# Post-norm layer with linear attention and a quantised feed-forward net: the down product as seven block products, in two parts between column blocks of gate and up

**Profiler page.** One profiled execution on the slowest core, in us unless ns is written; L12 is line 12 of the kernel. 1 busy time (PEld: TensorE's weight loads), 2 busy tenths in 40 slices (PEclk: granted clock), 3 DMA queues, 4 the chain that ended last, 5 costly groups with the idle time before them and its releaser, 6 DMA issues.

```text
span 1991.6 us, 40301 instructions; the slowest of 8 cores (1959.9 to 1991.6 us)
## 1 busy us (share of the span) xinstructions
PE 1876.2 (94%) x14818; PEld 1031.2 (52%) x14882; DVE 1208.6 (61%) x1836; ACT 945.1 (47%) x1261; POOL 385.4 (19%) x476
## 2 busy tenths in 40 slices
PE   4799999999998978999999999999999999999997
PEld 4577776766666633444444444444444444444443
DVE  0366665776876757976556556556556556556553
ACT  1466666566665633335335344434444444344340
POOL 2011121332221136401111111112112112111110
PEclk9899999999998989999999999999999999999999
DMA  9978897677776634264463573663653654644636
GB/s 143 221 247 274 257 276 211 181 239 224 218 192 191 202 91 127 48 158 108 136 151 103 150 148 87 168 135 88 163 136 93 159 131 108 162 119 116 148 87 178
DMA packets 260193, 317.38 MB, mean 159 GB/s; under 512 B 176928, under 2 KB 201632, under 8 KB 255904
## 3 DMA queue, kind: packets, MB, share of 16 engines
q1 hardware_dynamic: 210720, 193.14, 37.2%
q0 software_dynamic: 49280, 121.65, 23.6%
HBM read 251.82 MB, written 37.75 MB: 145 GB/s over the span
## 4 chain that ended last, share of the span: by engine, by line
PE 85%; DMA 7%; DVE 3%; issue 2%; ACT 1%; POOL 1%; another core or an unknown queue 0%; SPq 0%; DVEq 0%; POOLq 0%; ACTq 0%
PE pb L793 24%; PE pb L885 15%; PE pb L609 11%; PE pS L793 7%; PE pb L622 4%; PE pb L723 4%; PE pb L733 3%; PE pD L885 3%; PE pS L885 3%; PE pD L793 2%; DMA wk_sb<-wk 2%; DMA p0in<-wu 1%; PE pb L656 1%; PE pb L852 1%; DMA p0in<-wd 1%
## 5 line engine op out<-in xcount | busy, mean ns | idle before, releaser
L885 PE MATMUL pb<-ring,hqT 128*128 128x512 fp8e4 x1408 | 390.9, 379 | 0.0
L542 POOL TENSOR_TENSOR ht<-ht,hq 128x512 f32<-128x512 f32 x112 | 141.7, 1265 | 476.5 <-ACT hq L1448 476.5
L793 PE MATMUL pb<-wgs,xA 128*128 128x512 fp8e4 x896 | 230.0, 379 | 0.0
L885 PEld LDWEIGHTS pb<-ring,hqT 128*128 128x128 f16 x1408 | 137.7, 98 | 166.9 <-issue 3.1
L1469 ACT ACTIVATE ht<-ht,cons,qm 128x1024 f32<-128x1024 f32 x128 | 148.6, 1231 | 95.4 <-DVE qm L1165 88.9
L1110 DVE TENSOR_TENSOR ht<-pb,ht 128x512 f32<-128x512 f32 x128 | 88.4, 691 | 149.0 <-ACT ht L1429 98.8
L609 PE MATMUL pb<-xTb,wq_sb 128*128 128x128 bf16 x2048 | 131.9, 230 | 46.2 <-DMA wq_sb<-wq 23.2
L793 PE MATMUL pb<-wus,xS 128*128 128x512 fp8e4 x672 | 172.5, 379 | 0.0
L1429 ACT ACTIVATE ht<-pb,cons,xsc 128x512 f32<-128x512 f32 x128 | 99.4, 777 | 144.4 <-PE pb L793 103.3
L1173 DVE TENSOR_SCALAR hq<-ht 128x1024 f16<-128x1024 f32 x128 | 87.3, 693 | 123.0 <-DMA hqT<-hq 89.6
L1145 DVE TENSOR_REDUCE amp<-ht 128x1 f32<-128x1024 f32 x128 | 154.9, 1210 | 1.8
(11 more groups left out here) (151 smaller groups left out, 3084.4 us busy)
## 6 DMA issues: line engine op xcount, KB each, us to landing
ring<-w_hbm SPq DMA_DIRECT2D x128, 512.0 KB, 4.3
x_c<-x SPq DMA_DIRECT2D x32, 512.0 KB, 7.7
s_hbm<-x_c SPq DMA_DIRECT2D x32, 512.0 KB, 6.1
p0in<-wd POOLq DMA_DIRECT2D x32, 512.0 KB, 6.4
p0in<-wg POOLq DMA_DIRECT2D x32, 512.0 KB, 6.6
p0in<-wu POOLq DMA_DIRECT2D x32, 512.0 KB, 6.7
s1x<-s_hbm SPq DMA_DIRECT2D x32, 512.0 KB, 3.7
r2t<-s_hbm SPq DMA_DIRECT2D x32, 512.0 KB, 5.5
```

The lines of the kernel that those rows point to most:

```text
L542: eng.tensor_tensor(hsl, hsl, gsc[p % 2], ALU.mult).then_inc(p_m1, 1)
L793: mm = eng.matmul(bank[:], xo[:, x0 + ic * 128:x0 + (ic + 1) * 128], wsb[:, w0 + ic * step:w0 + ic * step + 512], start=first and ic == 0, ...
L885: mm = eng.matmul(bk[r][:], hqT[k][:, kt * 128:(kt + 1) * 128], ring[l % 4][:, wo_:wo_ + 512], start=(kt == 0), stop=(kt == 31))
```

**Starting point.**

| what | before |
| --- | --- |
| median of 3 runs | 1983.36 us (1982.15 to 1983.75) |
| profiled execution | 1993.09 us, span of its slowest core 1991.6 us |
| granted TensorE clock of that core | 0.983 |
| busy, share of the span: PE / DVE / ACT / POOL | 94% / 61% / 47% / 19% |
| DMA queues: hardware / software | 37.2% / 23.6% of 16 engines' span |
| chain that ended last, by engine | PE 85%, DMA 7%, DVE 3% |

**Computes.**

```python
def _act_quant(x):                      # per row, to integers of -128..127
    scale = 127.0 / clip(max(abs(x), axis=-1), 1e-05)
    return clip(round(x * scale), -128, 127) / scale
def _weight_quant(w):                   # to -1, 0, 1
    scale = 1.0 / clip(mean(abs(w)), 1e-05)
    return clip(round(w * scale), -1, 1) / scale
def _bitlinear(x, w):
    return einsum('bsi,oi->bso', _act_quant(x), _weight_quant(w))

x = layernorm(x + attention(x, W_q, W_k, W_v, W_o))
h = silu(_bitlinear(x, w_gate)) * _bitlinear(x, w_up)     # 4096 wide
x = layernorm(x + _bitlinear(h, w_down))                  # 1024 wide
```

**Modification.** For pairs 4 to 14 the down product is made as seven block products of 8 matmuls for each half (part) of the inner dimension, 112 matmuls for a pair in place of 128; the other pairs keep 128. In every pair from 2 on, part 0 of the down product of pair n-1 stands after column block 3 of pair n, and part 1 after block 7. Seven combined weight blocks need sums of weight blocks: GpSimd makes them in pairs 2 to 4, and keeps them in HBM. The scaling, rounding and turning of h of pair n-1 moves into blocks 0 to 2 of pair n. hq has two buffers in place of four, and GpSimd's gsc one in place of two. set_of(p) chooses the PSUM set.

```diff
+def y_is_seven(m):
+    return MW <= m < NP - 1          # MW = 4
+def set_of(p):
+    return p % 2 if p < 4 else (p + 1) % 2
...
-        hq = [E2(nc.sbuf_tensor(f"hq{i}", [C, 1024], F16)) for i in range(4)]
+        hq = [E2(nc.sbuf_tensor(f"hq{i}", [C, 1024], F16)) for i in range(2)]
+        yS = E2(nc.sbuf_tensor("yS", [128, D], F16))
+        gsc = E2(nc.sbuf_tensor("gsc", [C, 512], F32))
... TensorE
+            def y_product(m, part, i, bank, lhs, first):
+                w = y_piece(m, part, i)
+                for t in range(8):
+                    mm = eng.matmul(bank[:], lhs[:, t * 128:(t + 1) * 128],
+                                    w[:, t * 512:(t + 1) * 512], start=first and t == 0,
+                                    stop=t == 7, skip_group_check=True)
+                mm.then_inc(t_dr, 1)
+            def down_seven(m, part, n, p):
...
+                y_product(m, part, 0, bk["a"], hT(0, j), True)
+                p4(n, p)
+                e.wait_ge(v_yS, 4 * z + 1)
+                y_product(m, part, 1, bk["e"], yS, True)
+                p3(n, p)
+                e.wait_ge(s_ya, z + 1)
+                y_product(m, part, 2, bk["a"], hT(0, j + 1), False)
+                e.wait_ge(v_yS, 4 * z + 3)
+                y_product(m, part, 3, bk["b"], yS, False)
+                if p == 3:
+                    p1(n, 4)
+                elif n + 1 < NP:
+                    p1(n + 1, 0)
+                e.wait_ge(s_yc, z + 1)
+                y_product(m, part, 4, bk["b"], hT(1, j), False)
+                e.wait_ge(v_yS, 4 * z + 4)
+                y_product(m, part, 5, bk["c"], hT(0, j + 1), False)
+            def down_seven_end(m, part):
+                e.wait_ge(v_dn, DNFIRST[m, part] + 4 - part)
+                y_product(m, part, 6, SETS[part]["b"], hT(1, 2 * part + 1), False)
...
                 for p in range(8):
-                    p1(n, p)
+                    if not (p == 0 and y_is_seven(m - 1) or p == 4 and y_is_seven(m)):
+                        p1(n, p)
+                    e.wait_ge(v_S, 4 * (n - NPL) + 4)
                     p5(n, p)
+                    if p == 0 and y_is_seven(m - 1):
+                        down_seven_end(m - 1, 1)
+                    if p == 4 and y_is_seven(m):
+                        down_seven_end(m, 0)
-                    if p > 0:
+                    if p not in (0, 4):
                         p4(n, p - 1)
                     p6(n, p)
                     p2_(n, p)
-                    if p > 0:
+                    if p not in (0, 4):
                         p3(n, p - 1)
                     p7(n, p)
-                down(n - 1, n)
+                    if p in (3, 7) and y_is_seven(m):
+                        down_seven(m, p // 4, n, p)
+                    elif p in (3, 7):
+                        down_part(m, p // 4, n, p)
... VectorE
+            for n in range(NPL, NP):
+                m = n - 1
+                r = n - 2
+                seven = y_is_seven(m)
+                for p in range(8):
+                    if p > 0:
+                        add_d(n, p - 1)
+                    if p == 1:
+                        normalise(r, 0)
+                        h_round(m, 1, 2)
+                        h_round(m, 0, 2)
+                    if p == 2:
+                        normalise(r, 1)
+                        h_round(m, 1, 3)
+                        h_round(m, 0, 3)
+                    if p == 3:
+                        if n + 1 < NP:
+                            x_scales(2 * n + 2)
+                        if seven:
+                            y_sums_1(m, 0)
+                    if p == 4:
+                        h_max(n, 0, 0)
+                        h_max(n, 1, 0)
+                        if seven:
+                            y_sum_2(m, 0)
+                            mul0(n, 3)
+                            y_add_e(m, 0)
+                            y_sum_4(m, 0)
+                            y_add_a(m, 0)
...
+                    add_c(n, p)
+                    if p == 0:
+                        if y_is_seven(r):
+                            y_add_b(r, 1)
+                        h_round(m, 1, 1)
+                        h_round(m, 0, 1)
+                        stats(r, 0)
+                        stats(r, 1)
...
+                add_d(n, 7)
+                h_max(n, 1, 2)
+                if seven:
+                    y_sum_2(m, 1)
+                mul0(n, 7)
+                h_max(n, 0, 3)
+                h_max(n, 1, 3)
+                if seven:
+                    y_sum_4(m, 1)
+                h_scales(n, 1)
+                h_scales(n, 0)
+                if n + 1 < NP:
+                    x_sums(n + 1)
+                if seven:
+                    y_add_e(m, 1)
+                    y_add_d(m, 1)
+                    y_add_a(m, 1)
+                    h_round(n, 1, 0)
+                    h_round(n, 0, 0)
+                    y_add_c(m, 1)
... ScalarE
+            for n in range(NPL, NP):
+                m = n - 1
+                for p in range(8):
...
+                    copy_b(n, p)
+                    if p == 0 and n > NPL:
+                        for k in (1, 0):
+                            h_scale(m, k, 0)
+                    copy_q(n, p)
+                    if p == 0:
+                        for k in (1, 0):
+                            h_scale(m, k, 1)
+                    if p not in (0, 4):
+                        silu1(n, p - 1)
+                    silu0(n, p)
+                    if p in (1, 2):
+                        for k in (1, 0):
+                            h_scale(m, k, 1 + p)
... GpSimd, in pairs 2 to 4
+                        g = 3 + 5 * (n - 2) + (p + 1) // 2
+                        if p in (0, 1, 3, 5, 7) and g < 16:
+                            y_blocks(g)
```

More of the change, by code:

```diff
@@ L27 @@
 NPL = 2
+MW = 4
 class Lane:
@@ L115, in bank_table, with y_tables, scales_at, piece_at @@
     return banks
+def y_is_seven(m):
+    return MW <= m < NP - 1
+def y_tables():
+    first, dn, n, d = {}, {}, 0, 0
+    for m in range(NP):
+        for part in range(2):
+            first[m, part] = n
+            n += 7 if y_is_seven(m) else 4
+            dn[m, part] = d
+            d += 6 if y_is_seven(m) else 0 if part == 0 and m in (0, NP - 1) else 4
+    first[NP, 0], dn[NP, 0] = n, d
+    return first, dn
+def scales_at(n, k):
+    return 2 * n + (k if n < NPL else 1 - k)
+def set_of(p):
+    return p % 2 if p < 4 else (p + 1) % 2
+def piece_at(g):
+    n, r = g // 8, g % 8
+    return (0, r // 4, r % 4) if n == 0 else (n, 1 - r % 2, r // 2)
 def place(n, k, j):
-    return 8 * n + (4 * k + j if n == 0 else 2 * j + k)
+    return 8 * n + (4 * k + j if n == 0 else 2 * j + 1 - k)
 def build_program():
@@ L267, in build_program, with hT @@
         r2t = [E2(nc.sbuf_tensor(f"r2t{i}", [C, D], F32)) for i in range(2)]
-        gsc = [hq[i].ap().bitcast(F32) for i in range(2)]
+        def hT(k, j):
+            return hqT[k][:, j * 1024:(j + 1) * 1024]
         p0acc = p0w8[3].ap().bitcast(F32)[:, 0:48]
@@ L344, in x_T, with ring_load @@
                               in_=xq[k][:], transpose=True).then_inc(d_xop[k], 16)
-            def ring_load(l):
-                if l >= 8 * NP:
-                    return
+            def ring_load(m, part, i):
+                l = YFIRST[m, part] + i
                 if l >= 4:
                     e.wait_ge(t_dr, l - 3)
-                g = l % 8
-                eng.dma_start(out=ring[l % 4][:], in_=w8_hbm[:, g * 4096:(g + 1) * 4096]
+                if y_is_seven(m):
+                    src, g = ((w8_hbm, 0), (wt_hbm, 2), (w8_hbm, 1), (wt_hbm, 0), (wt_hbm, 3),
+                              (w8_hbm, 3), (wt_hbm, 1))[i]
+                    e.wait_ge(d_to, 16 * 16)
+                else:
+                    src, g = w8_hbm, i
+                g += 4 * part
+                eng.dma_start(out=ring[l % 4][:], in_=src[:, g * 4096:(g + 1) * 4096]
                               ).then_inc(d_ring[l % 4], 16)
@@ L400, in sync @@
             attention_done(e)
-            for l in range(4):
-                ring_load(l)
+            for i in range(4):
+                ring_load(0, 0, i)
             for k in range(2):
@@ L416, in sync @@
                 m = n - 1
-                if n + 1 < NP:
+                more = n + 1 < NP
+                rest = [(0, 1, i) for i in range(4)] if m == 0 else [
+                    (m, 1, i) for i in range(4, 7 if y_is_seven(m) else 4)]
+                if more:
                     x_T(2 * n + 2)
+                for a in rest[:1]:
+                    ring_load(*a)
+                if more:
                     x_T(2 * n + 3)
[L420 to L424, removed]
+                for a in rest[1:]:
+                    ring_load(*a)
+                for k in (1, 0):
+                    h_T(n, k, 0)
+                ring_load(n, 0, 0)
+                for k in (1, 0):
+                    h_T(n, k, 1)
+                for i in range(1, 4):
```

(258 more changed lines are left out.)

221 lines of the change are left out of this document (109 added, 112 removed).

**After the run.** Run time went up by 14.0%.

The changed kernel takes 2265.15 us (median of 4 runs, 2262.47 to 2327.18) against 1983.55 us (median of 4). The ratio is 1.1404, with a 95% interval of 1.1373 to 1.1434: 282 us slower. In the run of 2327.18 us the cores of one die had a clock of 0.88 to 0.90, and the ratio leaves that run out.

The account below looks back on a forecast made before the run. TensorE was taken to bound the feed-forward stage, busy 79.82 of 80 us. The terms summed as 1983 - 38 + 196 + 16 + 15 = 2172 us, range 2085 to 2225.

Parts of the forecast that it names:

- 38 us fewer matmuls: Down product in 11 pairs: 112 matmuls instead of 128, 176 x 0.216 us, saves 38 us if nothing new waits.
- 4.0 us idle in block 1 and again in block 2: Before P7: chain of about 4.9 us against one product of 0.86 us; 4.0 us idle per block, 8 us a pair.
- 3.4 us idle ahead of add_d: From add_c of block 0 to add_d: VectorE's work of about 6 us against three products, 2.6 us; 3.4 us idle.
- 2 to 3 more for two rounding buffers: Two hq buffers instead of four make roundings wait for transposes landing after 5.2 us: 2 to 3 us more.
- 1.5 us in 11 pairs for late sums and additions: Before the seventh product: scale sums and additions come late, perhaps 1.5 us in 11 pairs, 16 us.
- GpSimd's sums in pairs 2 to 4 and six more ring loads a pair: GpSimd's work on combined weights and the extra ring loads: held small beside the other terms, given no time.
- The last pair's quantisation is hidden less, and gaps may lower the clock: 15 us together.: End of the last pair, and TensorE's clock after gaps: both together add 15 us.
- 212 us (196 and 16): Idle terms: 14 us for each of 14 pairs, 196 us; late sums and additions in 11 pairs, 16 us.
- the other side, 1948 us: Scalings and roundings hide behind products, the 38 us come through: 1948 us; chance of faster by over 0.2% 0.07.

**Why the forecast was right in its direction, near in its idle time, and wrong in its size.**

The time measured was 2265.15 us; 2172 was predicted, between 2085 and 2225. The kernel is slower because the scaling and rounding of h, which ran beside 27.6 us of down matmuls, now stand in column blocks 0 to 2 in the queues of the engines that feed TensorE. TensorE idles about 12 us for it in each of 14 pairs, 174 us in all, and then works part of the time at half clock, which cost another 84 us in the whole stretch. The seven products are not the cause: with all pairs kept at 128 down matmuls and the rest as changed, the kernel took 2270.34 us.

In what follows add_c is VectorE's addition that product P7 of the same block waits for, add_d the one that comes after P7 and that P4, early in the next block, waits for, and silu0 is ScalarE's activation of a block.

- *38 us fewer matmuls.* Right as a count: 176 matmuls of 0.216 us. Waits of the seven products took most of it back; without them the idle time was 31 us less (216 against 247).
- *4.0 us idle in block 1 and again in block 2, from the loop silu0, two scalings, two roundings, add_c.* Right: 3.89 us in block 1 of pair 8, and 4.1 in block 2 of pair 10. With the roundings behind add_c the kernel took 2163.77 us, 101 us less, and P7 of block 1 did not wait. With the scalings ahead of silu0 it took 2193.55 us.
- *3.4 us idle ahead of add_d for two roundings and four statistics, and 2 to 3 more for two rounding buffers.* The first was near: in most pairs with seven products P4 waited 3.74 us. The working was loose, as the addition, roundings and statistics that it names add up to 4.8 us and not to 6; in pair 8 the way from the start of add_c to that of add_d took 6.5 us, with the waits for buffers in it. Only two of the four statistics are new ahead of add_d; the other two stood there before. With all four moved behind add_d the wait fell by 3.1 us (2219.93 us). The second part did not come on top: the roundings of block 0 waited 0.24 and 0.53 us for their transposes. The buffers came to matter in block 2, once the scalings no longer hid them: 4.55 us.
- *1.5 us in 11 pairs for late sums and additions.* The seventh product waited 13.1 us in 11 times, 1.2 each. Not foreseen were 2 us in block 5, where add_c, and so P7, stands behind the scale of x on VectorE; it cost about 20 us in all. The load of x for it (s1x) stands in SyncE's queue behind the weight loads into the ring, and these wait for TensorE to free their buffers: in pair 7 it was issued at 1404.98 us, 0.4 us behind such a load. It landed after 6.8 us (median), where it took 3.7 before, and VectorE waited for it:

```profile
1412.69 1.22 DVE L1230 TENSOR_REDUCE xsc<-s1x 128x1 f32<-128x1024 f32 x1 [3.37 <-DMA s1x<-s_hbm]
...
1415.33 1.86 PE L896 MATMUL pb<-wT,xA 128*128 128x512 fp8e4 x4 [2.75 <-DVE pb L1304]
```

- *GpSimd's sums in pairs 2 to 4 and six more ring loads a pair, held to be small.* The sums were: these pairs idle 13 to 14 us each, less than the 16 to 18 of most later ones. The ring loads are among what s1x stands behind, and the wait of block 5 stood in no pair of the run without seven products.
- *"The last pair's quantisation is hidden less, and gaps may lower the clock: 15 us together."* This is the step that failed. The last pair's end idles 18 us more than before, mostly because ring loads stand behind transposes, the stores of y and the loads of r2t:

```profile
2210.12 15.91 PE L967 MATMUL pb<-ring,hqT 128*128 128x512 fp8e4 x64 [6.25 <-DMA ring<-w_hbm]
...
2228.14 2.27 SPq L408 DMA_DIRECT2D r2t<-s_hbm  x2
2230.51 0.88 SPq L401 DMA_DIRECT2D ring<-w_hbm  x2
2238.34 15.46 PE L1010 MATMUL pb<-ring,hqT 128*128 128x512 fp8e4 x64 [12.31 <-DMA ring<-w_hbm]
```

The clock took 84 us: 399 matmuls at 1.2 GHz. Together that is 102 us where 15 stood, which is 87 of the 93 us missed. The idle time of all pairs but for that end had been forecast as 212 us (196 and 16), and was 217 (247 less the 12 of before and the 18 of the end). That this came so near is in part luck: the three waits of blocks 0 to 2 took 174 of the 196 us and the seventh products 14 of the 16, and the 20 us of block 5 and 9 us of starts late by under 0.5 us, which were not forecast, made up for it. That the clock's share is real was shown by filling the three waits of each pair with 17 matmuls that nobody uses: the kernel then took 2216.47 us, 49 less, with 154 us of matmuls more. The Trainium skill, "TensorE: Matmul & The Clock Gate", section "🎯 Why this matters for your kernels", says that idle gaps between bursts of matmuls bring the clock back to its lower level. The trace agrees: of 41 waits of 3 to 5 us, 35 had matmuls at half clock among the twelve behind them, and the granted clock behind one of them was 0.57. The size could be had only from the changed kernel's trace: a pair has about 30 matmuls at half clock, and 30 x 0.211 x 14 is 89 us. (The time given for the other side, 1948 us, is also 3 us off: 1983 less 38 is 1945.)

What stays open: what the seven products would bring with the quantisation placed well, and what the two rounding buffers and the divided down product cost by themselves. No run tried all moves together, and none put the four buffers back.

**What to carry to other kernels.**

When work is moved off a long stretch of matmuls into a tight rhythm of short products, write for each in-order queue what must be done between two hand-overs, and look for a loop that needs the rhythm's own output: here silu0 of a block stood ahead of scalings that this block's add_c waited for. Move the independent items to where that queue already waits, or behind the item that TensorE needs. Price each idle gap of some microseconds at the gap plus the matmuls behind it at half clock: here 17 us of gaps cost 6 us more in each pair.

**What the runs showed of the hardware that was not expected.**

Dropping to half clock does not need a long stop. After a wait of 1.96 us in block 5 of pair 10 two groups of matmuls already ran at half clock, and after one of 2.10 us in pair 8 none did. In the changed kernel matmuls at half clock came among the twelve behind 35 of 41 waits of 3 to 5 us, behind 3 of 7 waits of 1.9 to 3 us, and behind none of 12 waits of 1.4 to 1.7 us. So the same program has pairs with 9 and pairs with 38 such matmuls. In the kernel with the roundings behind add_c, a float16 subtraction on VectorE that took 0.68 us elsewhere took 1.76 us while GpSimd multiplied; that was so in 8 of its 22 times, and in all 8 they ran side by side for 1.2 us:

```profile
1438.28 0.67 DVE L1417 TENSOR_TENSOR yS<-hqT 128x1024 f16<-128x1024 f16 x1
...
1438.82 1.26 POOL L642 TENSOR_TENSOR ht<-ht,gsc 128x512 f32<-128x512 f32 x1 [6.43 <-ACT gsc L1742]
1438.87 1.76 DVE L1418 TENSOR_TENSOR hqT<-hqT 128x1024 f16<-128x1024 f16 x1
```

The Trainium skill, "GPSIMD Engine Reference", section "8. Key points", says that GpSimd shares its SBUF interfaces with VectorE and contends with VectorE instructions that have two SBUF inputs. Both operations here have two, and the trace agrees: 1.1 us longer beside a multiplication of 1.26 us.
